# The first units of a DLRM tower kernel: replication by TensorE, later layer 0, another order of gathers and row stores

**Profiler page.** One profiled execution on the slowest core, in us unless ns is written; L12 is line 12 of the kernel. 1 busy time (PEld: TensorE's weight loads), 2 busy tenths in 40 slices (PEclk: granted clock), 3 DMA queues, 4 the chain that ended last, 5 costly groups with the idle time before them and its releaser, 6 DMA issues.

```text
span 781.2 us, 7785 instructions
## 1 busy us (share of the span) xinstructions
PE 735.7 (94%) x2510; PEld 450.5 (58%) x2510; DVE 691.8 (89%) x515; ACT 378.9 (48%) x538; POOL 498.0 (64%) x420
## 2 busy tenths in 40 slices
PE   0799699899999999999999999999999999999987
PEld 0334365456666666656666666656666666556755
DVE  1229597999999999999999999999999999999894
ACT  1014254455445556455445555455454565555453
POOL 6766378578666776777667766777667766432231
PEclk9999899999999999999999999999999999999999
DMA  4579688888878777887777777887777877875500
GB/s 123 125 184 208 149 201 210 203 197 190 206 177 190 191 183 177 205 212 195 171 171 191 190 181 179 212 206 190 163 185 181 197 184 183 210 201 122 128 0 1
DMA packets 101837, 136.19 MB, mean 174 GB/s; under 512 B 73148, under 2 KB 79727, under 8 KB 89861
## 3 DMA queue, kind: packets, MB, share of 16 engines
q1 hardware_dynamic: 91252, 131.75, 69.4%
q0 software_dynamic: 10240, 2.64, 3.5%
q10 hardware_dynamic: 304, 1.31, 0.7%
HBM read 127.46 MB, written 8.20 MB: 174 GB/s over the span
## 4 chain that ended last, share of the span: by engine, by line
PE 76%; DMA 7%; DVE 5%; POOL 5%; issue 4%; SPq 3%; ACT 1%; DVEq 0%; ACTq 0%
PE cur L543 18%; PE cur L552 11%; PE cur L553 11%; PE cur L523 11%; PE cur L526 9%; PE cur L559 7%; POOL emb L184 4%; PE cur L533 4%; DMA near<-x_dram 3%; DVE zr L466 2%; DMA x_dram<-emb 2%; PE mlp_ps L579 2%; SPq L224 2%; DMA emb<-table,ids_sb 1%; PE mlp_ps L587 1%
## 5 line engine op out<-in xcount | busy, mean ns | idle before, releaser
L184 POOL DMA_INDIRECT emb<-table,ids_sb x320 | 304.2, 951 | 88.3 <-issue 77.9
L193 POOL TENSOR_TENSOR z_plo<-zr,z_hi 128x1024 fp32r<-128x1024 f32 (+1 forms) x96 | 193.6, 2017 | 180.1 <-ACT z_hi L327 151.6
L322 ACT ACTIVATE z_hi<-zs 128x1024 fp32r<-128x1024 f32 (+1 forms) x128 | 145.3, 1135 | 288.0 <-DVE zs L461 288.0
L552 PE MATMUL cur<-z_hi,w_hi 128*128 128x512 f32 x448 | 228.3, 510 | 0.0
L466 DVE TENSOR_TENSOR zr<-feat_rep,factor 128x1536 f32<-128x1536 f32 (+1 forms) x128 | 206.1, 1610 | 0.0
L543 PE MATMUL cur<-zr,w_sb 128*128 128x512 f32 x384 | 186.6, 594 | 4.3 <-DVE zr L466 4.2
L461 DVE TENSOR_TENSOR zs<-feat_rep,factor 128x1024 f32<-128x1024 f32 (+1 forms) x128 | 173.2, 1353 | 8.3 <-ACT factor L347 4.7
L474 DVE TENSOR_TENSOR z_lo<-zs,z_hi 128x1024 fp32r<-128x1024 f32 (+1 forms) x128 | 172.2, 1346 | 9.0 <-PE cur L559 7.8
L553 PE MATMUL cur<-z_hi,w_lo 128*128 128x512 f32 x448 | 177.2, 396 | 0.0
L523 PE MATMUL cur<-z,w_sb 117*128 117x512 f32 x256 | 119.7, 611 | 14.3 <-DVE z L447 14.1
L552 PEld LDWEIGHTS cur<-z_hi,w_hi 128*128 128x128 f32 x448 | 84.4, 188 | 45.0 <-issue 26.0
(11 more groups left out here) (51 smaller groups left out, 339.7 us busy)
## 6 DMA issues: line engine op xcount, KB each, us to landing
feat_rep<-x_dram SPq DMA_DIRECT2D x32, 1280.0 KB, 8.6
hid_rep<-h_dram SPq DMA_DIRECT2D x31, 1024.0 KB
near<-x_dram SPq DMA_DIRECT2D x32, 936.0 KB
own<-x_dram SPq DMA_DIRECT2D x32, 234.0 KB
hop<-x_dram SPq DMA_DIRECT2D x32, 234.0 KB
emb<-table,ids_sb POOLq DMA_INDIRECT x320
h_dram<-act SPq DMA_DIRECT2D x30, 128.0 KB, 3.7
x_dram<-emb SPq DMA_DIRECT2D x32, 80.0 KB
```

The source lines that it names most:

```text
L184: nc.gpsimd.indirect_dma_start(emb[q][:, g, :], None, table, bass.IndirectOffsetOnAxis(ids_sb[:, k:k + 1], 0)).then_inc(gathered[q], 16)
L193: nc.gpsimd.tensor_tensor(z_plo[k % PLO_BUFS][:, 0:POOL_LO[t], :], zr[n % ZR_BUFS][:, 0:POOL_LO[t], :], z_hi[n % HI_BUFS][:, DVE_LO[t]:SPL ...
L322: nc.scalar.activation(z_hi[n % HI_BUFS][:, 0:DVE_LO[t], :], zs[:, 0:DVE_LO[t], :], ACT.Copy).then_inc(hi_made, 1)
L552: nc.tensor.matmul(cur1[:], w1_hi[:, S_AT[t] + s, :], z_hi[n % HI_BUFS][:, s, :], start=False, stop=False)
```

**Starting point.**

| | us |
|---|---|
| three runs | 777.96, 781.19, 784.04 (median 781.19) |
| the profiled execution | 783.08 |
| its span in the trace | 781.2 |
| TensorE (PE) matmuls busy | 735.7 (94%) |
| VectorE (DVE) busy | 691.8 (89%) |
| ScalarE (ACT) busy | 378.9 (48%) |
| GpSimd (POOL) busy | 498.0 (64%), of which 320 gathers 304.2 |
| transfers of all queues | 136.19 MB, 174 GB/s over the span |
| one load of `near`, `hid_rep`, `feat_rep`, `own` | 936, 1024, 1280, 234 KB |

**Reference program.**

```
e = stack([tbl_f[ids[:, f]] for f in 39 tables], axis=1)          # 1024 x 39 x 16, fp32
z0 = einsum('bid,bjd->bdij', e, e).reshape(B, D, 39 * 39)
cur0 = relu(einsum('bdk,kl->bld', z0, W0))                        # layer 0: 1521 -> 128
next_h, direct0 = split(cur0, 2, axis=1)                          # 64 and 64
z1 = einsum('bid,bjd->bdij', e, next_h).reshape(B, D, 39 * 64)
cur1 = relu(einsum('bdk,kl->bld', z1, W1))                        # layer 1: 2496 -> 128
z = sum(concatenate([direct0, cur1], axis=1), axis=-1)            # 1024 x 192
h = concatenate([z, dense_ctx], axis=1)
y = relu(relu(h @ W_top1 + b_top1) @ W_top2 + b_top2) @ W_top3    # 208 -> 512 -> 256 -> 1
```

**Patch.** In unit 0 the `near` load and the way of the layer-0 result through HBM go. Two constant 0/1 matrices are loaded at the start, and TensorE multiplies them by the `own` rows into four PSUM banks (the replicated `near` rows) and by `next_h` into the `factor` banks (the replicated `hid` rows). VectorE takes unit 0's products from there. The layer 0 of unit 1 moves behind tile 1 of unit 0's layer 1, that of unit 2 behind its tile 3, those of units 3, 4 and 5 behind tile 2, 1 and 1 of units 1, 2 and 3. GpSimd makes 32 gathers before the first product (was 40) and up to 20 in unit 0 (was 12). SyncE loads `feat_rep` of units 0 and 1 earlier, stores unit 3's rows ahead of the load of unit 1's layer-0 result, and loads the tower's weights in unit 3 (was 1). 14 `keep_warm` matmuls are left of 23. `cur1` and `zs` become one PSUM tensor. From unit 4 on the order is as it was.

```diff
-FIRST_UNITS, POOL_GATHERS = 4, (2, 3, 3, 4)
+FIRST_GATHERS, UNIT0_GATHERS, POOL_GATHERS = 32, (3, 5, 6, 6), (2, 3, 3, 4)
+LATE_NEAR = {1: 1, 2: 0, 3: 0}
...
-FACTORS = [("own", 0, 0), ("hop", 0, 0), ("own", 1, 0), ("hop", 1, 0)]
-for _u in range(UNITS):
-    _own, _hop = ([("own", _u + 2, 0)], [("hop", _u + 2, 0)]) if _u + 2 < UNITS else ([], [])
+FACTORS = [("hid", 0, 0), ("hid", 0, 1), ("own", 1, 0), ("hop", 1, 0), ("hid", 0, 2), ("hid", 0, 3), ("own", 2, 0), ("hop", 2, 0)]
+for _u in range(1, UNITS):
     _hid = [("hid", _u, t) for t in range(TJ)]
-    FACTORS += _hid[:2] + _own + _hop + _hid[2:] if _u == 0 else _own + _hid[:1] + _hop + _hid[1:]
+    if _u + 2 < UNITS:
+        _n = LATE_NEAR.get(_u, -1) + 1
+        FACTORS += _hid[:_n] + [("own", _u + 2, 0)] + _hid[_n:_n + 1] + [("hop", _u + 2, 0)] + _hid[_n + 1:]
+    else:
+        FACTORS += _hid
 FACTOR_AT = {f: k for k, f in enumerate(FACTORS)}
+MOVED = [f for f in FACTORS if f[:2] != ("hid", 0)]
+MOVED_AT = {f: k for k, f in enumerate(MOVED)}
...
-                    for _ in range(POOL_GATHERS[t]):
+                    for _ in range(POOL_GATHERS[t] if u else UNIT0_GATHERS[t]):
...
+        near_pick = hid_rep[0][0:PAIR0, 0, 0:NEAR * PAIR0].rearrange("p (n l) -> p n l", l=PAIR0)
+        hid_pick = hid_rep[0][HALF:P, 2, :].rearrange("p (t l) -> p t l", l=P)
+        hop_first = hid_rep[0][0:PAIR0, 1, :]
+        own_first = hid_rep[0][0:PAIR0, 3, :]
         w0_back = z0[:, :, 0:WIDE]
...
+            sp.dma_start(near_pick, sel_near).then_inc(picks_in, 16)
+            sp.dma_start(hid_pick, sel_hid).then_inc(picks_in, 16)
...
+            def load_first():
+                sp.wait_ge(x_stored[0], stored(0))
+                sp.dma_start(own_first, bass.AP(x_dram.tensor, 0, [[U, FIELDS], [0, CYC], [1, U]])).then_inc(own_first_in, 16)
+                sp.dma_start(hop_first, bass.AP(x_dram.tensor, HOP * U, [[U, FIELDS], [U, CYC], [1, U]])).then_inc(hop_first_in, 16)
+
...
             def load_pair(u):
                 sp.wait_ge(x_stored[u % EB], stored(u))
-                if u:
-                    sp.wait_ge(factor_moved, FACTOR_AT["hop", u - 1, 0] + 1)
+                if u > 1:
+                    sp.wait_ge(factor_moved, MOVED_AT["hop", u - 1, 0] + 1)
                 sp.dma_start(own[:], bass.AP(x_dram.tensor, u * X_UNIT, [
                     [U, FIELDS], [0, CYC], [1, U]])).then_inc(own_in, 16)
-                if u:
-                    sp.wait_ge(z0_made, 2 * u)
+                if u > 1:
+                    sp.wait_ge(z0_made, far_made(u - 1))
                 sp.dma_start(near[:], bass.AP(x_dram.tensor, u * X_UNIT, [
                     [U, FIELDS], [NEAR * U, CYC], [1, NEAR * U]])).then_inc(near_in, 16)
                 sp.dma_start(hop[:], bass.AP(x_dram.tensor, u * X_UNIT + HOP * U, [
...
             def load_hidden(u):
-                if u >= 2:
-                    sp.wait_ge(factor_moved, FACTOR_AT["hid", u - 2, TJ - 1] + 1)
-                sp.wait_ge(h_stored[u % 2], 16 * (u // 2 + 1))
+                if u == 2:
+                    sp.wait_ge(z0_made, far_made(0))
+                    sp.wait_ge(near_spread, NEAR)
+                    sp.wait_ge(hid_spread, TJ)
+                elif u > 2:
+                    sp.wait_ge(factor_moved, MOVED_AT["hid", u - 2, TJ - 1] + 1)
+                sp.wait_ge(h_stored[u % 2], h_at(u))
...
             store_x(0)
-            load_pair(0)
+            load_first()
+            load_feat(0)
             store_x(1)
-            sp.wait_ge(near_in, 16)
-            sp.wait_ge(hop_in, 16)
-            load_feat(0)
             load_pair(1)
+            load_feat(1)
             store_x(2)
             load_pair(2)
+            store_x(3)
             load_hidden(1)
-            load_feat(1)
             for u in range(UNITS):
-                if u + 3 < UNITS:
+                if 0 < u and u + 3 < UNITS:
                     store_x(u + 3)
                 if 0 < u < UNITS - 1:
                     load_feat(u + 1)
...
                     load_pair(u + 3)
                 if u + 2 < UNITS:
                     store_hidden(u + 2)
-                if u == 1:
+                if u == 3:
                     load_tower()
...
+            def unit_first():
+                relu0(0)
+                round_hi(0, 0)
+                round_phi(0, 0)
+                round_hi(0, 1)
+                move("own", 1, 0)
+                round_phi(0, 1)
+                move("hop", 1, 0)
+                round_hi(0, 2)
+                round_phi(0, 2)
+                relu0(1)
+                store_hidden(1)
+                move("own", 2, 0)
+                round_hi(0, 3)
+                move("hop", 2, 0)
+                move("hid", 1, 0)
+
+            def unit_late(u):
+                if LATE_NEAR[u] == 1:
+                    move("hid", u, 1)
+                    round_hi(u, 0)
+                    relu1(u - 1)
+                    round_phi(u, 0)
+                    if u == 1:
+                        relu0(2)
+                    move("own", u + 2, 0)
+                    round_hi(u, 1)
+                    move("hid", u, 2)
+                    round_phi(u, 1)
+                    move("hop", u + 2, 0)
+                    round_hi(u, 2)
+                    move("hid", u, 3)
+                    round_phi(u, 2)
+                    round_hi(u, 3)
+                else:
+                    round_hi(u, 0)
+                    relu1(u - 1)
+                    move("own", u + 2, 0)
+                    round_phi(u, 0)
+                    move("hid", u, 1)
+                    move("hop", u + 2, 0)
+                    round_hi(u, 1)
+                    move("hid", u, 2)
+                    round_phi(u, 1)
+                    move("hid", u, 3)
+                    round_hi(u, 2)
+                    round_phi(u, 2)
+                    round_hi(u, 3)
+                relu0(u + 2)
+                if u + 1 not in LATE_NEAR:
+                    move("own", u + 3, 0)
+                move("hid", u + 1, 0)
+
+            def unit(u):
...
+            def make_z0_first():
+                dve.wait_ge(w0_folded, 1)
+                dve.wait_ge(own_first_in, 16)
+                dve.wait_ge(near_spread, 2)
+                times(z0[:, 0:2, :], wide[0:PAIR0, 0:2, :], own_first, 2).then_inc(z0_made, 1)
+                dve.wait_ge(near_spread, NEAR)
+                times(z0[:, 2:NEAR, :], wide[0:PAIR0, 2:NEAR, :], own_first, NEAR - 2).then_inc(z0_made, 1)
+                dve.wait_ge(hop_first_in, 16)
+                times(z0[:, NEAR:, :], wide[0:PAIR0, 0:FAR, :], hop_first, FAR).then_inc(z0_made, 1)
+
...
-            for u in range(2):
-                make_z0_near(u)
-                make_z0_far(u)
-            sum0(0)
-            sum0(1)
-            for u in range(UNITS):
-                ahead = 0 < u < UNITS - 2
+            def unit_first():
+                make_z0_first()
+                sum0(0)
+                dve.wait_ge(feat_in[0], 16)
+                make_products(0, 0)
+                make_lo(0, 0)
+                make_products(0, 1)
+                make_lo(0, 1)
+                make_z0_near(1)
+                make_z0_far(1)
+                make_products(0, 2)
+                make_lo(0, 2)
+                make_products(0, 3)
+                make_z0_near(2)
+                make_lo(0, 3)
+                make_z0_far(2)
+                sum0(1)
+
+            def unit_late(u):
+                dve.wait_ge(feat_in[u % 2], 16 * (u // 2 + 1))
+                for t in range(TJ):
+                    make_products(u, t)
+                    make_lo(u, t)
+                    if t == LATE_NEAR[u]:
+                        make_z0_near(u + 2)
+                    elif t == LATE_NEAR[u] + 1:
+                        make_z0_far(u + 2)
+                        sum1(u - 1)
+                    if t == 0 and u < 3:
+                        sum0(u + 1)
+                if LATE_NEAR[u] == 0:
+                    sum0(u + 2)
+
+            def unit(u):
+                ahead = u < UNITS - 2
                 if ahead:
                     make_z0_near(u + 2)
...
+            def spread_near():
+                pe.wait_ge(picks_in, 32)
+                pe.wait_ge(own_first_in, 16)
+                for t in range(NEAR):
+                    nc.tensor.matmul(wide[0:PAIR0, t, :], near_pick[:, t, :], own_first, start=True, stop=True).then_inc(near_spread, 1)
+
+            def spread_hid(t):
+                if t < 2:
+                    pe.wait_ge(act0_done, 1)
+                elif t == 2:
+                    pe.wait_ge(z0_made, near_made(1))
+                else:
+                    pe.wait_ge(z0_made, far_made(1))
+                nc.tensor.matmul(factor[FACTOR_AT["hid", 0, t] % 2][:], hid_pick[:, t, :], act0[0][HALF:, :], start=True, stop=True).then_inc(hid_spread, 1)
+
             def layer0(u):
                 if u:
                     pe.wait_ge(act0_done, u)
```

(134 more changed lines are left out.)

74 lines of the change are left out of this document (22 added, 52 removed).

**Outcome.** Change in run time: -0.54%.

| | before | after |
|---|---|---|
| median of 20 runs, us | 782.45 (777.96 to 784.05) | 778.66 (772.66 to 781.96) |
| ratio, 95% interval | | 0.9946 (0.9931 to 0.9961) |
| the profiled execution, its span, us | 783.08, 781.2 | 780.40, 778.6 |
| TensorE matmuls busy, us | 735.7 (94%) | 737.4 (95%) |
| transfers, MB | 136.19 | 134.40 |

The kernel is faster by half a per cent, 3.8 us, where 17 were forecast. The profiled execution after the change is 1.7 us above its median.

The account below looks back on a forecast made before the run. With TensorE always busy from unit 4 on, only unit 4's earlier start counts: 28 us without late rows, 15 to 19 after waits of about 6 and 5 us. So 781 - 17 = 764 us, 8 times in 10 between 752 and 775.

Parts of the forecast that it names:

- The premise that the change is worth what it brings forward the start of unit 4: Whole kernel: from unit 4 on nothing changes, so the gain is only how much earlier than 158.80 us unit 4 starts.
- the forecast's sum: Start to unit 4: first layer-1 product about 38 us, unit 0 about 27, units 1 to 3 21.5 to 22 each, plus waits.
- The first product at 38 us, 20 earlier: Unit 0: near products at about 28 us, some 9 us more to the first layer-1 product at about 38, 20 earlier.
- Units 1 to 3 at 21.5 to 22 us each: Units 1 to 3 after the change: each takes 21.5 to 22 us, so unit 4 begins at about 131 without late rows.
- Waits of 6 us for unit 2's near rows and 5 for unit 5's: Near rows arriving late: about 6 us of waiting for unit 2's and 5 for unit 5's, leaving a 15 to 19 us gain.
- The DMA engines would fill the stretch that moved 131 GB/s before: Transfers: 1.96 MB of loads dropped, about 10 us, and perhaps another 1 MB, 5 us, moved in the 131 GB/s stretch.
- The way to a slower kernel: Unit 3: eight gathers behind GpSimd's products make its near rows and later units some 8 us later, 789 us; slower by over 1%: 0.04.
- the forecast without late rows: Start of unit 4: at about 131 us if no row were late, a gain of 28 us.

**Why the prediction was wrong: 20 us won at the start, spent before unit 4.**

**The outcome.** The forecast was 764 us (752 to 775) and faster by over 1%; the kernel took 778.66 against 782.45 us, a ratio of 0.9946 (0.9931 to 0.9961). The direction was right, the size was not: a gain of 17 us was forecast and 3.8 came. The premise that the change is worth what it brings forward the start of unit 4 held roughly: the pairs with which it begins start at 154.53 us instead of 158.80, 4.3 earlier, and the spans of these two executions differ by 2.6 us.

**The main cause.** Unit 0's layer 1 starts 20.5 us earlier, but that start does not set the time. TensorE finishes layer 1 of unit 0 and layer 0 of units 1 and 2 at 83.84 us after the change and at 84.3 before, since these need the rows of units 1 and 2, which come no earlier than before: VectorE gets unit 1's near rows at 50.64 us (47.84 before) and unit 2's at 71.41 (67.51). The run that tests it held the first product of unit 0 back by 7.9 us: the kernel lost 0.7 us (1.8 by the ratios), and 1.3 us where units 2 and 3 had the ordinary order. It tests 8 of the 20 us; that the other 12 are worth as little is read from the trace.

What the change wins instead is, by the traces, the wait ahead of unit 1: with unit 3's pairs moved back TensorE no longer stands still for their near rows, 7.02 us before. No run tested this alone. A second wait, 3.65 us for unit 5's near rows ahead of unit 3, is gone too, but not because the pairs were moved back: with the ordinary order in units 2 and 3 VectorE took these rows at 126.14 us without a wait. Their load was issued at 111.96 us there, at 120.84 before the change; whether the earlier units or the later load of the tower's weights (issued from 102 to 107 us before, in unit 3 now) made this possible, no run separates. And 5.2 us are paid back in units 2 and 3 for their new order: with the ordinary order in these two alone the kernel took 773.51 us.

**Where the forecast's sum broke.** It had 27 us of work and 6 us of waiting from unit 0's first layer-1 product to unit 1's, and 69.5 to 71 us (three units and a wait of 5) from there to unit 4's start. In the trace the first stretch took 42.1 us (37.91 to 79.97), 9 too many: the work was 25 us, the waits 16.8, of which 4.58 and 8.00 for the near rows of units 1 and 2 and 2.35 for unit 1's layer-0 result. The second took 74.6 us (to 154.53), 4 too many.

**The first product at 38 us, 20 earlier: right.** It came at 37.91 (58.45 before).

**Units 1 to 3 at 21.5 to 22 us each: wrong, a cost left out.** The prediction took the late order for free. From relu1 to relu1 (ScalarE's rectification that closes a unit's layer 1), units 2 and 3 took 26.6 and 24.4 us; with the ordinary order in both, 22.1 and 22.3. The runs show the price of the order as a whole; where it arises is read from the trace. TensorE stood still in these two units for 0.78, 2.73, 0.78 and 2.15 us (1.66 and 0.81 in the ordinary order). Twice it waited for relu1 itself, between the layer 1 of two units. The 2.73 us follow a wait of VectorE ahead of unit 2 (3.26 us); behind them the granted clock was 0.50 in 117.6 to 119.6 us. The 2.15 us come from ScalarE's program: in the late order the copy of the own rows of unit u + 2 comes behind relu1 of unit u - 1, and relu1 waits until TensorE has finished that unit. The trace has relu1 of unit 2 at 135.30 and the copy right behind it at 135.80; VectorE, which needs the copy, stood still for 3.92 us, and then TensorE waited for VectorE. In the ordinary order the copy ran at 124.22, ahead of relu1 at 130.50. The Trainium skill, "PSUM — Partial Sum Buffer", section "Engine vs sequencer instructions", says that the queues of ScalarE, VectorE and GpSimd are strictly first in, first out; the trace agrees, the copy started as relu1 let it go.

**Waits of 6 us for unit 2's near rows and 5 for unit 5's: the first too small, the second not there.** Unit 2's cost 8.00 us, and unit 1's, for which nothing was set down, 4.58. Unit 5's near rows caused no wait in either order. At the end of the kernel late rows, taken alone, cost 3.8 us: with the rows of units 1 to 4 stored without waiting for gathers the kernel took 774.83 us. It adds to that of the order, 769.41 us with both gone.

**The DMA engines would fill the stretch that moved 131 GB/s before: wrong in sign.** In 20 to 40 us they moved 109 GB/s, in 40 to 60 149 (188 before), in 60 to 80 164 (185 before). The bytes taken out did not bring the rows forward, since the loads waited for rows that were not yet gathered. An early bulk load even delays them: the last gather of unit 2 took 11.98 us to land instead of 6.25, with the 1280 KB load for unit 1 on its way, and with that load put back behind unit 2's pairs its rows were stored at 48.49 instead of 53.87 us. The Trainium skill, "DMA: Bandwidth & Descriptors", section "Issuing engines are not separate DMA queues", says that transfers started by ScalarE, SyncE and GpSimd run on the same 16 DMA engines and interleave; the landing times agree. But moving this load gains nothing: with it put back the kernel took 778.48 us, as unit 1's layer-0 result was then loaded no earlier (73.01 us against 72.28), and with the load of that result moved ahead of unit 3's row store as well, 779.68.

**The way to a slower kernel: did not happen.** It was that unit 3's near rows come 8 us later than 88.88 us because its last gathers stand behind GpSimd's products. VectorE took them at 89.20 us without a wait, and in the late order it comes to them only then.

**What stays open.** With the waits for gathers and the late order of units 2 and 3 both taken away the kernel took 769.41 us, a gain of 12.8 us, where the forecast without late rows was a gain of 28. So 15 us of its sum stay open, and the trace of that run shows where they lie, not what would bring them back: from unit 0's first layer-1 product to unit 1's it took 35.9 us (27 forecast), with 2.1 and 4.1 us of waiting for near rows whose loads had not landed and 3.3 us for unit 1's layer-0 result, which still goes through HBM; unit 1, still in the late order, took 26.3 us (22 forecast). No run replicated unit 1's result on TensorE too, or put unit 1 back into the ordinary order. Nor does a run separate idle time from the low clock behind it: the mean granted clock of the profiled executions was 0.993 with the change, 0.996 with the ordinary order in units 2 and 3 and 1.000 with both losses gone, and 0.007 of 778.6 us is 5 us.

**What to carry to other kernels.**

An earlier start of the first tile is worth only what the second and third tile's inputs allow: follow their chain (here gather, row store, replicated load, layer 0, and back through HBM) before counting the start as gain; a run that holds the new start back tells in one number what that part of it is worth. When work is moved behind other work on an engine that takes its work in program order, look at what then stands in front of it: here the late order of two units cost 5 us, more than the whole change gained, in one place because a copy stood behind a wait for TensorE. Taking bytes out of a stretch helped nothing here, as the stretch waited for the producer of the data and not for the DMA engines.

**What the runs showed of the hardware.**

The wait is not all that an idle TensorE costs. Before the change, after 7.02 us of idle time, the eight records of layer 0's first part took 5.61 us (3.60 one unit later, at full clock); these are the stretches of the kernel before (PE busy, granted clock, DMA share, GB/s):

```profile
84.00:91.00 7.00, 0.29 (x2) 0.81 0.60 149
91.00:94.00 3.00, 2.69 (x3) 0.50 0.45 122
94.00:97.00 3.00, 3.00 (x7) 0.80 1.03 218
97.00:100.00 3.00, 3.00 (x9) 1.00 1.06 224
```

In 91 to 94 us the granted clock was half, the lower of its two levels (1.2 of 2.4 GHz), and the whole clock was back from 97 us on. So the wait of 7.02 us cost TensorE some 2 us more.

An issue on SyncE can itself stand still: in the kernel before, three row stores issued behind bulk loads (1024 and 1280 KB, issued at 59.55 and 60.17 us) held its queue for 13.64 us, where three took 1.68 at an emptier moment:

```profile
33.25 1.68 SPq L224 DMA_DIRECT2D x_dram<-emb  x3
...
62.71 13.64 SPq L224 DMA_DIRECT2D x_dram<-emb  x3
```
